# Order of TensorE's work in a sparse graph-attention layer: the one-hot rows and finished nodes are turned ahead of the gathered scores' product

### What is the reference?

```python
def _gat_layer(h, adj_mask, W_l, lw, lb, a):
    Wh = h @ W_l
    L1, L2 = (lw[:C], lw[C:])
    u = Wh @ L1 @ a
    v = Wh @ L2 @ a
    c = lb @ a
    e = jax.nn.leaky_relu(u + v.T + c, negative_slope=ALPHA)
    scores = jnp.where(adj_mask, e, NEG_INF)
    att = jax.nn.softmax(scores, axis=1)
    return jax.nn.elu(att @ Wh)
...
# in _L0_gnn_ref, GDEP = 2: layers 0 and 1 of the kernel
for i in range(GDEP):
    h = ALPHA * x + (1.0 - ALPHA) * _gat_layer(h, mask, W[i], lin_w[i], lin_b[i], attn[i])
    outs.append(h)
ho = jnp.concatenate(outs, axis=-1)
return ho @ mlp_w + mlp_b
...
x = _layernorm(x + _L0_gnn_ref(...), axis=-1)   # kernel layers 0 and 1
x = _layernorm(x + _L1_gnn_ref(...), axis=-1)   # kernel layer 2: mean over neighbours
x = _layernorm(x + _L2_gnn_ref(...), axis=-1)   # kernel layer 3: attention
x = _layernorm(x + _L3_gnn_ref(...), axis=-1)   # kernel layer 4: attention
```

### What was edited?

`slot_values` and its wait on `q_ready` move from the head of TensorE's turn to behind `turned_rows` and the turns of the nodes of groups g-3 and g-2. What is computed is the same, and no other engine's program is touched. Layer 2 has no attention and so none of the moved lines.

```diff
                 def turn_of(g, i, b):
-                    if gat and has(g):
-                        gn = g + (gats_before(l) * NGR + 1)
-                        pe.wait_ge(q_ready, gn)
-                        slot_values(st[:, b, :, :], 4)
-
                     if l == 1 and has(g - 3):
                         turn(3, g - 3, 1 - b, Sparse)
                     if gat and has(g):
                         turned_rows(g, b)
                     if l < NL - 1 and has(g - 2):
                         turn(AFTER[l][0], g - 2, b, Sparse)
+                    if gat and has(g):
+                        gn = g + (gats_before(l) * NGR + 1)
+                        pe.wait_ge(q_ready, gn)
+                        slot_values(st[:, b, :, :], 4)
                     if gat and has(g):
                         pe.wait_ge(mb_copied, g * BATCHES + ((gats_before(l) - 1) * NGR + 1) * BATCHES)
                         pe.wait_ge(um_ready, gn)
                         own_to_edges(lambda j: mb[:, j * P:(j + 1) * P])
```

### Where does the old version spend its time?

How to read it: one execution, slowest core, us unless ns; L and a number is a source line. 1 busy time by engine, 2 the same in 40 slices (tenths; PEclk the granted TensorE clock), 3 DMA queues, 4 the chain that set the end, 5 groups by cost and what they waited for, 6 DMA issues and landing times.

```text
span 2456.8 us, 39697 instructions
## 1 busy us (share of the span) xinstructions
PE 1671.7 (68%) x11942; PEld 1367.3 (56%) x11942; DVE 1644.4 (67%) x6960; ACT 945.9 (39%) x1265; POOL 1366.6 (56%) x1401
## 2 busy tenths in 40 slices
PE   4657877777775637888863666663788884666665
PEld 3324544445444536777753665563777773566655
DVE  2558898888888446777852445543777774667776
ACT  4567777777770023333321111111233231222332
POOL 2023425334254277777607777746777772777773
PEclk9767788878876556655655555555555555555555
DMA  9999999999991112222201222211222220222121
GB/s 332 303 371 419 409 402 404 407 395 396 407 405 20 20 27 31 35 33 34 32 11 28 36 35 35 35 25 26 33 34 34 35 34 16 30 35 33 31 34 23
DMA packets 133495, 336.81 MB, mean 137 GB/s; under 512 B 76589, under 2 KB 78637, under 8 KB 100462
## 3 DMA queue, kind: packets, MB, share of 16 engines
q1 hardware_dynamic: 89774, 286.41, 31.1%
q0 software_dynamic: 43520, 48.13, 13.0%
HBM read 321.03 MB, written 13.40 MB: 136 GB/s over the span
## 4 chain that ended last, share of the span: by engine, by line
DMA 30%; POOL 19%; issue 18%; PE 15%; DVE 12%; ACT 4%; SPq 1%; DVEq 1%; POOLq 0%; ACTq 0%
DMA adjq<-adj 23%; POOL arena L491 19%; PE ps L693 7%; DMA arena<-table,arena 6%; PE ps L544 4%; DVE arena L1401 2%; PE ps L559 2%; ACT arena L912 1%; PE ps L675 1%; PE ps L757 1%; SPq L395 1%; ACT arena L900 1%; DVE arena L1374 1%; DMA table<-tab 1%; ACT arena L923 1%
## 5 line engine op out<-in xcount | busy, mean ns | idle before, releaser
L491 POOL DMA_INDIRECT arena<-table,arena x1360 | 1349.2, 992 | 1055.5 <-issue 415.5
L693 PE MATMUL ps<-arena 128*128 128x66 f32 x3680 | 738.2, 396 | 223.1 <-DVE arena L1451 90.4
L693 PEld LDWEIGHTS ps<-arena 128*128 128x128 f32 x3680 | 726.1, 308 | 235.0 <-issue 195.7
L900 ACT ACTIVATE arena<-adjq 128x2048 bf16<-128x2048 int32 x256 | 489.0, 1910 | 211.8 <-DMA adjq<-adj 210.7
L923 ACT ACTIVATE arena<-arena 128x1408 f32<-128x1408 bf16 (+1 forms) x128 | 182.4, 1426 | 613.6 <-DVE arena L1374 313.0
L1374 DVE TENSOR_SCALAR arena<-arena 128x128 bf16<-128x128 bf16 x1472 | 361.8, 274 | 2.9 <-issue 2.9
L642 PE MATMUL ps<-arena 128*128 128x512 bf16 (+2 forms) x1792 | 332.7, 359 | 0.0
L642 PEld LDWEIGHTS ps<-arena 128*128 128x128 bf16 x1792 | 149.3, 119 | 188.1 <-issue 138.4
L675 PE MATMUL ps<-arena 128*128 128x48 bf16 x1472 | 69.7, 214 | 266.9 <-DVE arena L1401 266.8
L912 ACT ACTIVATE arena<-ps 128x512 bf16<-128x512 f32 (+1 forms) x288 | 150.9, 575 | 247.6 <-PE ps L757 247.5
L675 PEld LDWEIGHTS ps<-arena 128*128 128x128 bf16 x1472 | 61.8, 117 | 277.6 <-DVE arena L1401 212.0
(11 more groups left out here) (158 smaller groups left out, 1869.6 us busy)
## 6 DMA issues: line engine op xcount, KB each, us to landing
adjq<-adj SPq DMA_DIRECT2D x256, 1024.0 KB, 8.8
arena<-table,arena POOLq DMA_INDIRECT x1360
table<-tab SPq DMA_DIRECT2D x80, 138.0 KB, 3.5
arena<-x_turned SPq DMA_DIRECT2D x1, 2048.0 KB, 15.2
result<-nodes SPq DMA_DIRECT2D x16, 128.0 KB, 2.0
w<-weights SPq DMA_DIRECT2D x1, 346.8 KB
nodes<-x SPq DMA_DIRECT2D x1, 0.2 KB, 22.6
```

The source lines that it names most:

```text
L491: pool.indirect_dma_start(feat[:, b, e, :], None, tables[l % 2], bass.IndirectOffsetOnAxis(ap=idx[:, at:at + 1], axis=0)).then_inc(gathere ...
L693: mm = pe.matmul(ps[:, 6, k * TC:(k + 1) * TC], rows[:, j, :], edges(e), start=(e == SPAN[k][0]), stop=(e == SPAN[k][1] - 1))
L900: act.activation(ab[:, b, r * QC:(r + 1) * QC], adjq[:, r, :], ACT.Copy, accum_out=rs[:, bass.ds(t, 1), r]).then_inc(converted, 1)
```

### How fast was the old version?

| | |
|---|---|
| median of 3 runs | 2455.73 us |
| profiled execution | 2458.53 us, span 2456.8 us |
| TensorE busy (matmul) | 1671.7 us, 68% |
| VectorE busy | 1644.4 us, 67% |
| ScalarE busy | 945.9 us, 39% |
| GpSimd busy | 1366.6 us, 56% |
| mean granted TensorE clock | 0.611 |
| gathers begin, layers 1, 2, 3, 4 | 862.8, 1291.0, 1668.6, 2069.2 us from the span's start |

### What was predicted before the run?

VectorE bounds layer 1 and keeps pace with layer 3's gathers; layer 4 waits for gathers. Layer 3's 14, layer 1's 16 and the tails' minus 3 make +27, shaded to +24 us: 2480 us, 8 times in 10 between 2462 and 2497.

### What happened to the run time?

The kernel now needs 0.64% more time.

| | before | after |
|---|---|---|
| median of 5 runs | 2456.65 us (2452.36 to 2460.68) | 2472.06 us (2469.6 to 2476.99) |
| ratio | | 1.0064, 95% interval 1.0046 to 1.0081 |
| profiled execution, span | 2458.53, 2456.8 us | 2472.17, 2470.4 us |
| mean granted TensorE clock | 0.611 | 0.623 |

A forecast was written before the change was run, and what follows sets the result against it.

The forecast's parts named there:

- The step on layer 1: Layer 1, VectorE-bound from its middle: six pairs of turns lose 2.5 to 3 us each, plus tail, about 16 us.
- The step on layer 3: Layer 3, every second turn without TensorE idle time: 5 to 7 pairs lose 2 to 3 us, about 14 us.
- The steps on layers 2 and 4 and on the tails: Layer 2 untouched; layer 4's delay, about 1 us, hidden by gather waits; layer tails give back 1 us each, minus 3.
- The sum: All terms over the whole kernel: +27 us, shaded to +24 as buffers leave some slack, giving 2480 us.

### Why the direction was right and the size too large

**The main cause.** In layer 1 the change puts some 6 us of TensorE's work (two turns of nodes and the one-hot rows) ahead of the product of the gathered scores (`slot_values`, L675), while TensorE had idled less than 1 us ahead of it in every second turn of the layer's middle. VectorE needs that product for its row maxima, and TensorE needs the maxima for its next step, `own_to_edges` (L685), so the two now wait for each other in turn. VectorE's idle time ahead of the two instructions that need L675 and L685 rose from 22.1 to 31.1 us in that layer, and the layer's stretch (from its first gather to the first of the next layer) from 428.2 to 439.6 us. With the new order in layer 1 alone the kernel took 2473.55 us (1.0062, 1.0049 to 1.0075), which is the whole change's 1.0064; with it in layers 3 and 4 alone it took 2458.92 us (1.0007, 0.9995 to 1.0020).

**What bounds the product's place.** A layer has 16 turns, one for each group of nodes. A turn's L685 needs both VectorE's maxima and TensorE's own program ahead of it. In one turn of layer 1 before the change the maxima were ready at 7.0 us behind the start of the turn's scores and TensorE at 9.4. Where VectorE waits for the product, the maxima come about 3.7 us behind its start. An estimate from these numbers: in that turn the product could start at 9.4 - 3.7 = 5.7 us instead of 1.1 before L685 slipped. The whole change moved the product to 6.4 us and L685 to 10.1; with the last turn of nodes left behind the product they came at 5.5 and 9.4. Five other turns had L685 at 8.2 to 8.4 us before, so a bound of 4.5 to 4.7, and there the whole change brought it to 10.1 to 11.0. Only in the turns between, where TensorE did idle some 3 us, did L685 move ahead, from 8.2 to 7.6. The doses bear this out, in every case with the new order in layer 1 alone:

| ahead of the product in layer 1 | VectorE idle ahead of what needs L675 and L685 | stretch of layer 1 | ratio of the kernel |
|---|---|---|---|
| nothing (before) | 22.1 us | 428.2 us | 1 |
| one turn of nodes | 8.1 us | 415.6 us | 0.9967 (0.9955 to 0.9980) |
| one turn of nodes, the rows | 24.6 us | 430.1 us | 1.0015 (1.0005 to 1.0026) |
| two turns of nodes, the rows | 32.9 us | 439.8 us | 1.0062 (1.0049 to 1.0075) |

The largest step is from one turn of nodes to one turn and the rows, 14.5 us: the product then starts at 5.5 us instead of 2.4, and VectorE asks for it at some 4 us. Whether the rows cost anything there beyond that delay was not separated. That one turn of nodes ahead made the kernel faster was not foreseen either: L685 came 2.2 us earlier in a turn of the layer's middle, 0.6 us of it by TensorE starting earlier and 1.6 us by a granted clock of 0.79 instead of 0.50. Why the clock is higher in that order was not separated. The differences of the idle times to before (-14.0, +2.5, +10.8 us) follow those of the stretch (-12.6, +1.9, +11.6 us).

**The clock was not the main cause, though the trace suggests it.** After the change TensorE idles 2.96 us for the maxima, the stretch of the node product behind it (1149.5 to 1153.0 us) has a granted clock of 0.50, the 1.2 GHz level, and the node product takes 59.3 us over layer 1 instead of 41.4. With the new order in layer 1 alone and that wait filled by 18 matmuls per turn the same product ran at 1.00, the 2.4 GHz level, and took 36.3 us in all, yet the stretch of layer 1 was 437.4 us against 439.8 without the filling, and the kernel 2466.58 us (1.0044, 1.0028 to 1.0059). By the layer's stretch 2.4 of its 11.6 us are due to the slow clock behind that wait. By the whole kernel it is 1.0044 against 1.0062, some 4 of 15 us, and the two intervals overlap; most of the loss stayed either way. The Trainium skill (TensorE: Matmul & The Clock Gate, Part 1: The HAM clock gate) says that the default state is throttled and activity releases it; the trace agrees in that the filled wait was followed by 1.00 and the idle one by 0.50.

**The step on layer 1** said that a pair of turns loses 2.5 to 3 us from the layer's middle on, 16 us with the tail. Measured were 11.4 us. The reason held, the sizes and the places did not. The three pairs of the middle (turns 6 to 11, counted from 0) lost 1.3 us together. The work ahead of the product had been estimated at 7 us, which would have moved L685 from 9.4 to 11.8 us, by 2.4; measured, the product came 5.4 to 5.6 us later and L685 slipped by 0.7 to 1.0 us in one turn of a pair. In one such turn TensorE did that work at a granted clock of 0.83 (1138.5 to 1149.0 us) where before it was 0.50 (1141.2 to 1149.6 us), so that the second turn of nodes took 1.09 us instead of 1.97. In the other turn of a pair, where about nothing was to change, L685 came 0.6 us earlier. The rest of the loss came where L685 had stood at 8.2 to 8.4 us: 3.7 us in turns 4 and 5, 1.5 in turns 12 and 13, and 5.4 from turn 14 to the first gather of layer 2; up to turn 3 the layer gained 0.4. That the total is near the forecast is in part luck.

**The step on layer 3** said that nearly every second turn loses 3 us, which the gathers do not hide, 14 us in all. It failed: the layer's stretch grew by 4.0 us after the whole change and 4.1 us with the new order in layers 3 and 4 alone. Of the 4.0 us, 2.7 are a longer time of GpSimd's gathers themselves, without a wait for a buffer, and 1.3 lie behind them. The slip itself exists: with the new order in layers 3 and 4 alone L685 came 10.1 us behind the scores in such a turn instead of 7.4. But the turn before it gets 0.7 us back, and what VectorE loses first uses up its waits for the gathers. In the profile of the whole change these waits stood ahead of almost every turn (2.65 to 4.25 us in turns 3 to 11), TensorE had its work done in them, and only the last three turns had the product more than 5 us late.

**The steps on layers 2 and 4 and on the tails.** Layer 4 was forecast unchanged and moved by 0.5 us, less than its scatter in the five kernels with the old order there (381.5 to 385.4 us): VectorE waits some 4 us for each gather there, which hides the product's delay of 0.6 us at most. The tails were to give back 1 us each, though the 16 us of layer 1 also counted its tail as a loss; in layers 1 and 3 they cost. From the last turn's start to the next layer's first gather, layer 1 took 64.5 us instead of 60.7 and layer 3 45.4 instead of 44.1, since by then VectorE waits little or not at all for gathers (0.33 and 1.77 us ahead of layer 3's last two turns) and the work ahead of the product stands bare. Layer 2, whose program is the same, took 380.4 us against 377.6, and 379.5 to 381.1 in the five other kernels. The 379.5 us are of the kernel with the new order in layers 3 and 4 alone, in which everything up to the end of layer 2 keeps the old order; so 2 of the 2.8 us come without any new order ahead of them, and the one profile of before is the odd one. Why is open.

**The sum** said +24 us, 2480 us; the measured time was +15.4 us, 2472.06. Stretch by stretch, layer 1 came to 11.4 us instead of 16, layer 3 to 4.0 instead of 14, layer 2 to 2.8 and layer 4 to 0.5 instead of nothing, and the tails, which are part of these, cost instead of giving 3 back. Against that the profile after the change was 5.1 us shorter ahead of layer 1, where both kernels run the same program.

### What carries over to other kernels?

Work moved ahead of a wait is free only up to what the engine idles before it, plus the slack of whoever waits for the result behind it. Add up both chains that meet at the next join, and move just enough to make them equal. Here, with one turn of nodes ahead, the maxima were ready at 6.8 us behind the scores in a turn of the layer's middle and TensorE at 7.2, and the kernel gained 10 us. With the rows ahead as well TensorE waited 2.1 us for the maxima in such a turn and the kernel lost 3 us; with a second turn of nodes on top it lost 15. Look at the turns without idle time, and at the last turns of a stage, for there the wait that was to be filled does not exist.

### What did the runs show of the hardware?

VectorE's turns of layers 1 and 3 have a gap of 2.8 to 3.1 us that no wait explains, once in two turns (before, VectorE's timeline):

```profile
1118.37 1.01 DVE L1401 TENSOR_TENSOR arena<-arena 128x816 bf16<-128x816 bf16 x1 [3.00 <-issue]
```

They stand ahead of turns 6, 8, 10 and 12, where a pass of the loop over pairs of groups begins, and neither ahead of turn 4, where the loop is entered, nor of turns 14 and 15, which are written out behind it. The Trainium skill (Runtime: NRT & Kernel Launch, Instruction fetch mechanics) says that a taken branch whose target is outside the fetched window stalls the engine; the place of the gaps agrees, and no run here took the loop away.

GpSimd's time for the 272 gathers of layer 3, without a wait above 1 us in it, was 352.7 to 354.8 us in the five kernels with the old order in that layer, 356.5 after the whole change and 350.0 with the new order in layers 3 and 4 alone. The last two have the same order in layer 3 and differ by 6.5 us, more than the layer's stretch moved by the change. One profile of a layer that the gathers pace thus says little about a few us.
